# Fused patch embedding, attention and quantized feed-forward: where two value products and one diagonal bank stand in a head's chunks

## The chip, the cores and the metric

One core of a Trainium2 chip runs the whole kernel in one launch. The metric is the device time of that launch in microseconds, the median of several runs. TensorE is PE in the profile (PEld is its weight load), VectorE is DVE, ScalarE is ACT, GpSimd is POOL, SyncE is SP and SPq is its DMA queue.

## The reference, cut to what matters

```python
h = tok(x, conv_w, conv_b, pos_table)              # 8 images, 1024 patches of 768 values -> 192
h = concatenate([h, take(weight.T, x_txt)], axis=1)  # and 32 text tokens: S = 1056 rows an image
h = h + attn(layernorm(h)); h = h + ffn(layernorm(h))
# attention: 8 images x 12 heads, head width 8, causal
scores  = q @ k.T / sqrt(8)
scores  = scores * causal - 10000 * (1 - causal)
weights = softmax(scores)
ctx     = weights @ v                              # then W_back, W_proj, b_proj
```

The change touches attention alone: for each of the 96 heads, causal scores over 1056 rows, their softmax, and the product with the values.

## The kernel before, in words

There are three stages: embedding and projection (to about 277 us of the profile), attention (277 to about 960 us), and output projection with the feed-forward part.

In attention each head's scores are computed twice.

**Row scores** (`row_scores(u, n)`, bank n of head u) find the maximum of each query row. A head has ten banks of 512 score columns in an order given by the table `BANKS`: two diagonal banks (`DIAG`), each of which holds four 128x128 diagonal blocks and gets two masks (L1396 four times, L1399 of 512 columns, L1402 of 256: 1280 streamed columns), and eight banks for the four pairs of query tiles (7 with 0, 6 with 1, and so on), one of four blocks (`FOUR`, 512 columns) and one of three (`REST`, 384 columns) for each pair, all by L1419. DVE reads each bank with one reduction: L1060 for a diagonal bank, L1066 for the others. The banks live in four PSUM banks in turn: `claim` makes PE wait until DVE has read the bank of four uses ago. Right after its first diagonal bank DVE also does `best_of_blocks` of the head before (L1045). Every fourth head (u divisible by 4, called a text head here) has three more banks for the text queries (`text_scores`, L1381 to L1388), which stand behind the bank of index `TEXT_AFTER` = 1 and are read by L1055 and L1057.

**Scores** (`scores(seq, n)`, chunk n of head seq) are computed again, transposed and with the maxima subtracted inside the product (L1458, masks L1464). Ten chunks of 512 columns (the last of 288) cover key tiles 8 (the text), 7, 6, down to 0. Three PSUM banks hold chunks in turn: chunk n waits until ACT has done the exponentials of chunk n-3 (`exp_done`). ACT does one exponential a chunk (L920) into the SBUF buffer `w32`.

**Value products** (`times_v(seq, j)`, L1487, fp32) multiply key tile j's exponentials with the values, into one PSUM bank; with tile j they have read all of its exponentials. `AV_AFTER` puts tiles 8 to 4 behind chunk 5 and tiles 3, 2 behind chunk 8 of the same head. `BEHIND_AFTER` puts tiles 1, 0, which need the last chunk's exponentials, behind a chunk of the next head. ACT copies the finished bank to SBUF (`av_out`, L848) behind its exponential of chunk 2 of the next head (`AV_OUT_AT`).

PE's instructions are written out in one order: chunk n of head seq is interleaved by column count (`in_turn`) with bank n of head seq+3 (`LEAD`). The two streams lie on different halves of the array's rows, so that they run side by side; the two streams of one chunk are both issued before the next chunk begins. The loop is:

```python
for n in range(NS2):
    in_turn(scores(seq, n), row_scores(u, n) if u < HEADS else keep_busy(seq, n))
    if seq:
        for j in BEHIND_AFTER.get(n, ()):
            times_v(seq - 1, j)
    if n == TEXT_AFTER and u % TEAM == 0 and u < HEADS:
        text_scores(u)
    for j in AV_AFTER.get(n, ()):
        times_v(seq, j)
```

ACT's loop waits, for each chunk, on `s2_done` and on the value products of the head before that still read the part of `w32` to be overwritten; behind chunk 9 it copies the row maxima of head seq+2 (L841). Every engine takes its instructions strictly in order.

Of the kernel before, what the change touches and what calls it, by code (L numbers as in the profile page):

```python
# [99 lines left out]
TEXT, TEXT_TEXT, DIAG, FOUR, REST = "text", "text by text", "diagonal", "four blocks", "the other blocks"  # L100
PAIRS = (7, 6, 5, 4)
LEAD = 3
TEAM = 4
AV_AFTER = {5: (8, 7, 6, 5, 4), 8: (3, 2)}
BEHIND_AFTER = {1: (1, 0)}
AV_OUT_AT = 2
HEADS = B * H
NBLK = NT * NT


BANKS = ((DIAG, 0), (DIAG, 1), *((kind, big) for big in PAIRS for kind in (FOUR, REST)), None)
TEXT_AFTER = 1


def uses_of(u):


    banks = [(u, x) for x in BANKS if x]
    if u % TEAM == 0:
# [86 lines left out]
def early_fusion_kernel(nc, xT, idx, conv_w, conv_b, pos, emb, w_attn, p_q, p_k, p_v, w_back, w_proj, b_proj,  # L206
# [9 lines left out]
    with ExitStack() as ctx:  # L216
# [718 lines left out]
        def _(dve):  # L935
# [101 lines left out]
            def best_of_blocks(u):  # L1037

                x = u % RING2
                dve.wait_ge(s1_read, NTH[u, BANKS[-2]] + 1)  # L1040
                if u >= RING2:
# [243 lines left out]
        def _(pe):  # L1285
# [139 lines left out]
            def row_scores(u, n):  # L1425

                if BANKS[n] and u < HEADS:
                    kind, which = BANKS[n]
                    if u % H == 0 and n == 0:
# [41 lines left out]
            def times_v(seq, j):  # L1471


                b, hh = divmod(seq, H)
                pe.wait_ge(exp_done, seq * NS2 + DONE_AT[j] + 1)
                if j == NT and seq:
                    pe.wait_ge(av_read, seq)
                value = vt[:, b % RING2, hh] if j == NT else vs[:, b % RING2, j // GRP, hh, j % GRP]
                for c in range(QT if j < NT else 1):
                    tiles = NTT - j if c == 0 else NT - j  # L1480
                    mine = w32[:, POFF[j]:POFF[j] + (P * tiles if j < NT else NTXT)]
                    if j < NT:
                        mine = mine.rearrange("p (t q) -> p t q", q=P)[:, :, QG * c:QG * c + QG]
                    place = avP[32 * c:32 * c + VW, QG * j:QG * (j + tiles)]
                    if j < NT:
                        place = place.rearrange("p (t q) -> p t q", q=QG)
                    last = mm(place, value, mine, start=j == (NT if c == 0 else NT - 1), stop=True, skip_group_check=True)  # L1487
                last.then_inc(av_step, 1)
# [147 lines left out]
            def in_the_tail(seq, n):  # L1636

                if seq == TAIL:
                    if n == 1:
                        sum_weights()  # L1640
                    if n in (2, 4, 6, 8):
                        spread_sums(0, n // 2 - 1)
                if seq == TAIL + 1 and n in (0, 2, 4):
                    project(n // 2)
                if seq == TAIL + 1 and n in (5, 6, 7, 8):
                    spread_sums(1, n - 5)
                if seq == HEADS - 1 and n == 0:
                    project_text(0, RING2)
                if seq == HEADS - 1 and n in (3, 5, 7):
                    project(CGRP + n // 2 - 1)  # L1650
                if seq == HEADS - 1 and n == 9:
                    tokens_across(0)
# [8 lines left out]
            for seq in range(HEADS):  # L1661
                u = seq + LEAD
# [5 lines that stand above are left out]
# [4 lines left out]
                    in_the_tail(seq, n)  # L1672
            for n in sorted(BEHIND_AFTER):
                for j in BEHIND_AFTER[n]:
                    times_v(HEADS - 1, j)
# [64 lines left out]
```

## Time and profile before

| | us |
|---|---|
| median of 3 runs | 1241.19 |
| lowest and highest | 1237.16, 1248.36 |
| the profiled execution, its own time | 1244.4 |
| its span | 1242.6 |

| engine | busy us | share of the span |
|---|---|---|
| PE | 1111.7 | 89% |
| PEld | 735.9 | 59% |
| DVE | 988.5 | 80% |
| ACT | 789.3 | 64% |
| POOL | 282.8 | 23% |

A share is an average over three stages. PE's busy time counts each matmul from its issue to its modelled end, which lies behind the streaming of its columns, so that an array which waits for a few tenths of a us still looks busy. The starts of instructions are therefore what to read in the timelines.

### The profile page before, as it was taken

What the parts mean: (1) busy time and instruction counts of PE and PEld (TensorE: products, weight loads), DVE (VectorE), ACT (ScalarE), POOL (GpSimd) and SP (SyncE); (2) the same over time, 40 slices, a digit from 0 to 9 for tenths busy, and PEclk for the clock granted to TensorE, in tenths of its full rate; (3) what the DMA queues carried; (4) which work ended last, traced back from release to release, by engine and by line L of the source; (5) the groups of instructions that cost most, each with busy time, mean ns of one, the idle gap of its engine ahead of it and who ended that gap; (6) DMA issues with size and microseconds to landing.
All of it is one profiled execution on the core that took longest, in us unless ns stands there. A gap on an engine that the chain in (4) does not pass through costs nothing.

```text
span 1242.6 us, 39265 instructions
## 1 busy us (share of the span) xinstructions
PE 1111.7 (89%) x15183; PEld 735.9 (59%) x15183; DVE 988.5 (80%) x2266; ACT 789.3 (64%) x1595; POOL 282.8 (23%) x901
## 2 busy tenths in 40 slices
PE   5869999989999999999999999999988877775775
PEld 5758888854555555555555555555554455554554
DVE  2435555549998988999889898898994899999995
ACT  0212112213888887888888788888874787785784
POOL 5001000111122122121221212212110334433451
PEclk9789999986999999999999999999998899998998
DMA  9356787731422403314133042240410111220101
GB/s 276 79 155 193 209 215 225 214 104 30 83 51 46 92 24 69 69 32 87 43 58 80 19 88 55 44 89 27 115 50 9 39 58 55 90 67 24 55 29 30
DMA packets 84718, 104.94 MB, mean 84 GB/s; under 512 B 18200, under 2 KB 72633, under 8 KB 82587
## 3 DMA queue, kind: packets, MB, share of 16 engines
q1 hardware_dynamic: 84450, 102.39, 32.4%
q8 instruction: 115, 1.88, 0.7%
q14 instruction: 57, 0.47, 0.1%
q0 software_dynamic: 96, 0.20, 0.0%
HBM read 64.03 MB, written 37.81 MB: 82 GB/s over the span
## 4 chain that ended last, share of the span: by engine, by line
PE 65%; DVE 23%; issue 6%; DMA 2%; SPq 2%; ACT 1%; POOL 1%; DVEq 0%; ACTq 0%; POOLq 0%
PE psum L1487 21%; PE psum L1458 12%; PE psum L1293 9%; PE psum L1325 4%; DVE blocks L1066 4%; PE psum L1464 3%; PE psum L1419 3%; DVE shared L1159 3%; DVE textmax L1055 3%; DVE shared L1180 2%; PE psum L1396 2%; PE psum L1331 2%; PE psum L1402 2%; DVE shared L1187 1%; PE psum L1399 1%
## 5 line engine op out<-in xcount | busy, mean ns | idle before, releaser
L920 ACT ACTIVATE shared<-psum 128x512 f32<-128x512 f32 x960 | 505.4, 583 | 135.5 <-PE psum L1464 112.3
L1066 DVE TENSOR_REDUCE blocks<-psum 128x4 f32<-128x512 f32 (+1 forms) x768 | 423.0, 616 | 51.8 <-PE psum L1419 51.8
L1458 PE MATMUL psum<-qs,ks 51*128 51x512 bf16 (+7 forms) x1728 | 327.5, 279 | 9.6
L1487 PE MATMUL psum<-shared,vs 128*9 128x160 f32 (+8 forms) x6144 | 284.3, 295 | 0.0
L1419 PE MATMUL psum<-ks,qs 51*128 51x512 bf16 (+1 forms) x960 | 223.2, 324 | 6.4 <-DVE textmax L1055 6.1
L1464 PE MATMUL psum<-below,halves 64*128 64x64 bf16 (+3 forms) x1920 | 206.7, 195 | 0.0
L1458 PEld LDWEIGHTS psum<-qs,ks 51*128 51x128 bf16 x1728 | 128.5, 94 | 129.9 <-ACT shared L920 77.3
L1487 PEld LDWEIGHTS psum<-shared,vs 128*9 128x9 f32 x6144 | 131.2, 90 | 73.3 <-issue 50.0
L1464 PEld LDWEIGHTS psum<-below,halves 64*128 64x128 bf16 x1920 | 149.2, 95 | 25.9 <-issue 0.7
L1293 PE MATMUL psum<-shared 128*128 128x192 f32 x768 | 138.3, 339 | 21.4 <-DMA shared<-in_xT 18.0
L1293 PEld LDWEIGHTS psum<-shared 128*128 128x128 f32 x768 | 131.8, 200 | 21.9 <-issue 21.8
L1060 DVE TENSOR_REDUCE blocks<-psum 128x4 f32<-128x512 f32 x192 | 131.9, 687 | 2.0 <-PE psum L1402 1.8
L742 POOL COPY nmsort<-nmax 128x4 f32<-128x4 f32 x96 | 17.9, 186 | 449.0 <-DVE nmax L1045 448.6
L972 DVE TENSOR_TENSOR shared<-psum,shared 128x192 f32<-128x192 f32 x64 | 22.7, 357 | 110.6 <-PE psum L1293 110.1
L1419 PEld LDWEIGHTS psum<-ks,qs 51*128 51x128 bf16 x960 | 76.3, 94 | 21.8 <-DVE textmax L1055 11.7
L858 ACT ACTIVATE shared<-psum,dq 128x768 f32<-128x768 f32 x66 | 59.5, 902 | 39.8 <-PE psum L1559 38.5
L815 ACT COPY shared<-psum 96x512 f32<-96x512 f32 (+1 forms) x34 | 17.7, 570 | 98.1 <-PE psum L1316 98.1
L1396 PE MATMUL psum<-ks,qs 51*128 51x128 bf16 x768 | 75.4, 219 | 1.1 <-ACT shared L822 1.0
L1399 PE MATMUL psum<-above,halves 64*128 64x512 bf16 x192 | 74.3, 387 | 0.0
L1180 DVE SCALAR_TENSOR_TENSOR shared<-shared,q,g2b 128x768 f32<-128x768 f32 x66 | 66.5, 1011 | 1.1 <-POOL q L792 0.7
L1325 PE MATMUL psum<-shared,wqkv 97*96 97x512 f32 (+3 forms) x136 | 65.0, 624 | 2.3 <-ACT shared L815 2.3
L1573 PE MATMUL psum<-identf,shared 128*128 128x128 f32 x396 | 58.5, 286 | 7.2 <-ACT shared L874 4.7
(156 smaller groups left out, 1692.4 us busy)
## 6 DMA issues: line engine op xcount, KB each, us to landing
shared<-in_xT SPq DMA_DIRECT2D x15, 1536.0 KB, 8.6
context<-av SPq DMA_DIRECT2D x96, 118.1 KB, 1.9
qs<-q_parts SPq DMA_DIRECT2D x96, 99.0 KB
ks<-k_parts SPq DMA_DIRECT2D x96, 99.0 KB
embedded<-shared SPq DMA_DIRECT2D x16, 384.0 KB, 9.2
shared<-embedded SPq DMA_DIRECT2D x8, 768.0 KB, 5.1
q_parts<-shared SPq DMA_DIRECT2D x16, 288.0 KB, 2.7
k_parts<-shared SPq DMA_DIRECT2D x16, 288.0 KB, 3.7
```

The lines of the kernel that those rows point to most:

```text
L920: nc.scalar.activation(w32[:, n * BANK:n * BANK + CHUNK_W[n]], s2P[(seq * NS2 + n) % RING3][:, 0:CHUNK_W[n]], ACT.Exp).then_inc(exp_done, 1)
L1060: nc.vector.tensor_reduce(ends, by_block.rearrange("p (i e) k -> p i e k", e=2), AX_X, ALU.max, negate=True).then_inc(s1_read, 1)
L1066: nc.vector.tensor_reduce(blocks[:, x, at:at + many], by_block[:, 0:many], AX_X, ALU.max, negate=True).then_inc(s1_read, 1)
L1180: nc.vector.scalar_tensor_tensor(out=wC[:, n % RING2], in0=gl[:, g % RING2, k], scalar=q2[:, g, k:k + 1], in1=g2b[:], op0=ALU.mult, op1=AL ...
L1293: last = mm(convP[t % RING2], xt[:, half, k, t * P:t * P + P], convw[:, k, :], start=k == 0, stop=k == KT - 1)
L1325: last = mm(qkP[which][:, 0:cols], wqkv[0:DH + a, a, which, :], zT[0:DH + a, a, 0:cols], start=a == 0, stop=a == 1)
L1396: mm(place[:, P * i:P * i + P], q[:, P * t:P * t + P], kk[:, P * t:P * t + P], start=i == 0, stop=True, skip_group_check=True)
L1399: mm(place, halves[half:half + HALF, 1:3].rearrange("p a c -> p (a c)"), above[half:half + HALF], start=False, stop=True, skip_group_check ...
L1419: last = mm(place[:, at:at + hi - lo], q[:, P * t:P * t + P], kk[:, lo:hi], start=True, stop=True, skip_group_check=True)
L1458: last = mm(place[:, at:at + w], kk[:, keys], q[:, P * j + a:P * j + a + w], start=True, stop=True, skip_group_check=True)
L1464: last = mm(place[:, at:at + wide], halves[half:half + HALF, rows[0]:rows[1]].rearrange("p a c -> p (a c)"), below[half:half + HALF, first ...
L1487: last = mm(place, value, mine, start=j == (NT if c == 0 else NT - 1), stop=True, skip_group_check=True)
```

## The change

Three lines of tables:

```diff
-BEHIND_AFTER = {1: (1, 0)}
+BEHIND_AFTER = {2: (1, 0)}
...
-BANKS = ((DIAG, 0), (DIAG, 1), *((kind, big) for big in PAIRS for kind in (FOUR, REST)), None)
+PAIR_USES = tuple((kind, big) for big in PAIRS for kind in (FOUR, REST))
+BANKS = ((DIAG, 0), *PAIR_USES[0:2], (DIAG, 1), *PAIR_USES[2:], None)
```

The value products of tiles 1 and 0 stand behind chunk 2 of the next head. The banks of a head come as DIAG 0, FOUR 7, REST 7, DIAG 1, FOUR 6, REST 6 and so on. `TEXT_AFTER`, `AV_OUT_AT`, `LEAD` and the two rings keep their values, so the text banks now stand behind FOUR 7, ahead of REST 7. Line numbers behind the tables grow by one. No instruction is added, removed or resized.

PE in an ordinary head before, from the last mask of bank 0 to chunk 2 (L1396, L1399, L1402 are a diagonal bank, L1419 another bank, L1458 and L1464 a chunk, L1487 a value product):

```order
L1402 MATMUL psum<-above,halves 128x4x64
L1458 MATMUL psum<-qs,ks 128x384
L1396 MATMUL psum<-ks,qs 128x128 x3
L1464 MATMUL psum<-below,halves 128x32
...
L1399 MATMUL psum<-above,halves 128x512
L1464 MATMUL psum<-below,halves 128x64
L1464 MATMUL psum<-below,halves 128x128
L1402 MATMUL psum<-above,halves 128x4x64
L1487 MATMUL psum<-shared,vs 9x256
...
L1458 MATMUL psum<-qs,ks 128x416
L1419 MATMUL psum<-ks,qs 128x512
```

The same place in the changed kernel, from chunk 2 on (L1459 and L1465 are a chunk, L1420 a bank, L1397, L1400, L1403 a diagonal bank, L1488 a value product):

```order
L1459 MATMUL psum<-qs,ks 128x416
L1420 MATMUL psum<-ks,qs 128x384
...
L1465 MATMUL psum<-below,halves 128x96
L1488 MATMUL psum<-shared,vs 9x256
...
L1459 MATMUL psum<-qs,ks 128x512
L1397 MATMUL psum<-ks,qs 128x128 x4
L1465 MATMUL psum<-below,halves 128x32
L1400 MATMUL psum<-above,halves 128x512
L1403 MATMUL psum<-above,halves 128x4x64
L1459 MATMUL psum<-qs,ks 128x64
```

The value products have moved from behind chunk 1 to behind chunk 2, and the second diagonal bank from chunk 1 to chunk 3, directly behind them.

DVE's reads in a text head of the changed kernel (L1061 a diagonal bank, L1046 `best_of_blocks`, L1067 the other banks, L1056 and L1058 the text banks):

```order
L1061 TENSOR_REDUCE blocks<-psum 128x2x2
L1046 TENSOR_REDUCE nmax<-blocks 128x8
L1067 TENSOR_REDUCE blocks<-psum 128x4
L1056 TENSOR_REDUCE textmax<-psum 128x1 x2
L1058 TENSOR_REDUCE textmax<-psum 128x1
L1067 TENSOR_REDUCE blocks<-psum 128x3
L1061 TENSOR_REDUCE blocks<-psum 128x2x2
```

Before, both diagonal banks came first, then the text banks, then the eight others; now the text banks stand between the first FOUR and the first REST.

## Rows read from the trace of the kernel before

**Rows 1.** Stretch of 100 us in mid attention: engine busy us, PEclk, DMA share, GB/s.
```profile
500.00:600.00 100.00, 97.54 (x1921) 57.42 (x1921) 89.91 (x178) 82.65 (x180) 20.75 (x109) 1.00 0.31 65
```

**Rows 2.** Costliest groups: line, engine, op, shapes, count | busy us, mean ns | idle before, releasers.
```profile
L920 ACT ACTIVATE shared<-psum 128x512 f32<-128x512 f32 x960 | 505.4, 583 | 135.5 <-PE psum L1464 112.3 <-PE psum L1458 16.7
...
L1458 PEld LDWEIGHTS psum<-qs,ks 51*128 51x128 bf16 x1728 | 128.5, 94 | 129.9 <-ACT shared L920 77.3 <-issue 31.8
```

**Rows 3.** Timeline of ACT, an ordinary head: start us, duration us, instruction, [idle before].
```profile
595.72 1.08 ACT L920 ACTIVATE shared<-psum 128x512 f32<-128x512 f32 x2
597.70 0.60 ACT L920 ACTIVATE shared<-psum 128x512 f32<-128x512 f32 x1 [0.90 <-PE psum L1464]
598.19 0.39 ACT L848 COPY av<-psum 105x288 f32<-105x288 f32 x1
```

**Rows 4.** Timeline of PE, the same head, chunk 0 to the next head's chunk 0.
```profile
594.99 0.22 PE L1396 MATMUL psum<-ks,qs 51*128 51x128 bf16 x1
...
595.43 0.27 PE L1402 MATMUL psum<-above,halves 64*128 64x256 bf16 x1
...
595.53 0.32 PE L1458 MATMUL psum<-qs,ks 51*128 51x384 bf16 x1
...
595.82 0.24 PE L1464 MATMUL psum<-below,halves 64*128 64x64 bf16 x2
595.99 0.27 PE L1402 MATMUL psum<-above,halves 64*128 64x256 bf16 x1
596.18 1.08 PE L1487 MATMUL psum<-shared,vs 128*9 128x256 f32 x16
597.20 0.35 PE L1458 MATMUL psum<-qs,ks 51*128 51x416 bf16 x1
...
597.50 0.38 PE L1458 MATMUL psum<-qs,ks 51*128 51x512 bf16 x1
...
597.75 0.38 PE L1458 MATMUL psum<-qs,ks 51*128 51x64 bf16 x2
...
598.35 0.32 PE L1458 MATMUL psum<-qs,ks 51*128 51x352 bf16 x1
...
598.76 0.20 PE L1487 MATMUL psum<-shared,vt 128*9 128x32 f32 x1
...
601.51 0.22 PE L1396 MATMUL psum<-ks,qs 51*128 51x128 bf16 x1
```

**Rows 5.** Timeline of DVE, the same head.
```profile
595.75 0.69 DVE L1060 TENSOR_REDUCE blocks<-psum 128x4 f32<-128x512 f32 x1
...
596.49 0.68 DVE L1060 TENSOR_REDUCE blocks<-psum 128x4 f32<-128x512 f32 x1
597.63 2.22 DVE L1066 TENSOR_REDUCE blocks<-psum 128x4 f32<-128x512 f32 x4 [0.46 <-PE psum L1419]
```

**Rows 6.** Timeline of PE, the text head that begins at 601.51.
```profile
602.71 1.08 PE L1487 MATMUL psum<-shared,vs 128*9 128x256 f32 x16
603.72 0.62 PE L1381 MATMUL psum<-ks,qtext 128*64 128x512 bf16 x4
...
604.41 0.35 PE L1458 MATMUL psum<-qs,ks 51*128 51x416 bf16 x1
...
605.52 0.39 PE L1419 MATMUL psum<-ks,qs 51*128 51x512 bf16 x1 [0.26 <-DVE textmax L1055]
...
606.20 0.20 PE L1487 MATMUL psum<-shared,vt 128*9 128x32 f32 x1
...
608.96 0.22 PE L1396 MATMUL psum<-ks,qs 51*128 51x128 bf16 x1
```

**Rows 7.** Timeline of DVE, the same text head.
```profile
603.01 0.68 DVE L1060 TENSOR_REDUCE blocks<-psum 128x4 f32<-128x512 f32 x1
604.17 1.29 DVE L1055 TENSOR_REDUCE textmax<-psum 128x1 f32<-128x512 f32 x2 [0.48 <-PE psum L1381]
...
605.48 4.33 DVE L1066 TENSOR_REDUCE blocks<-psum 128x4 f32<-128x512 f32 x8
```

## The prediction

> **What bounds the kernel now.** I read the busy shares by stretch first. In mid attention PE is busy 97.5 of 100 us at a granted clock of 1.00, the upper level of 2.4 GHz, DVE 90 and ACT 83 [rows 1]. None of these says which one limits, since a PE that waits a little still shows as busy, so I went to the costliest groups for their waits. ACT's exponentials stood idle 135.5 us, nearly all of it for scores, and the weight loads of the scores stood 77.3 us behind those same exponentials [rows 2]. Each of the two engines waits for the other once a head: that is a loop, and the timelines of one head show it.
>
> PE starts chunk 0 at 594.99, chunk 1 at 595.53 and the value products of tiles 1 and 0 at 596.18; chunk 2 begins at 597.20, chunk 3 at 597.50, chunk 4 at 597.75 [rows 4]. Chunk 5 begins at 598.35. Its 704 streamed columns and the step to the value products take 0.41 us (598.35 to 598.76), and 0.09 of that is the step (below), so a chunk of 704 columns costs 0.32. Chunk 4 also has 704 columns and was through at 597.75 + 0.32 = 598.07: PE stood 0.28 us. What it waited for is the exponential of chunk 2, which ran from 597.70 to 598.30 because ACT had been idle for 0.90 us, until PE had got through two diagonal banks and the value products to chunk 2 [rows 3]. Then both have work in store until the next head. The ordinary head's period is 601.51 - 594.99 = 6.52 us [rows 4], the text head's 608.96 - 601.51 = 7.45 [rows 4, 6].
>
> DVE has less to do than that: from the start of the first diagonal read to the second 0.74, then 0.68, then 4.33 for the eight others [rows 5, 7], some 5.7 us a head after taking out their overlap; in a text head three more reads in 605.48 - 604.17 = 1.31 us [rows 7], so 7.0. ACT is further from its limit. So PE's order of work, plus its one wait a head, sets the time.
>
> **The change, step by step, ordinary head.** I count from the start of chunk 0 to the start of chunk 5, which is 3.36 us before. Afterwards:
> - Chunk 0 with the first diagonal bank: unchanged, 0.54.
> - Chunk 1 now has FOUR 7 (512 columns) beside its 832 columns of scores and masks, so the scores set its length. Their last two masks stand at 595.82, the second about 0.03 later with 128 columns (0.05 at 2.4 GHz): 595.90 - 595.53 = 0.37, against 0.65 before [rows 4].
> - Chunk 2 with REST 7: 0.30 as before (597.20 to 597.50).
> - The step to the value products: the last mask before them starts at 595.99 with 256 columns (0.11), they start at 596.18, so 0.09 [rows 4]. Then 1.02 for the products (596.18 to 597.20), the same instructions as before.
> - Chunk 3 with the second diagonal bank. No row shows this pair, so I bound it. In chunk 0 the next chunk's first matmul starts 0.10 behind the start of L1402 (595.43, 595.53), because it lies on the other half of the array and need not wait for the columns of the last mask. L1402 starts 0.44 behind the first block. Chunk 3's scores have but 544 columns (0.23), so the diagonal bank's issue sets it: at least 0.44, at most 1280 columns, 0.54. It is nearest to chunk 0's row without that chunk's own score tail: I take 0.45.
> - Chunk 4: 0.32.
>
> The sum is 0.54 + 0.37 + 0.30 + 0.09 + 1.02 + 0.45 + 0.32 = 3.09, if PE need not wait. It need not: ACT goes from the exponentials of chunks 0 and 1 straight to chunk 2, whose scores are there at about 596.4, and ends it at about 597.3; chunk 5 asks for it at 594.99 + 3.09 = 598.08, some 0.7 later. Gain: 3.36 - 3.09 = 0.27 us. Put another way: the wait of 0.28 goes, and chunks 0 to 3 with the step grow from 1.74 (597.75 - 594.99 less the products' 1.02) to 1.75, or to 1.84 if chunk 3 costs all its 1280 columns.
>
> What is behind stays in step. The copy L848 now waits for the value products behind chunk 2, with the exponential of chunk 3 behind it on ACT: products end at about 597.35 (596.30 + 1.02 and the drain), the exponential of chunk 2 ends about then too, so ACT loses almost nothing, and chunk 3's scores are there only at about 597.7. Chunk 6 needs that exponential, done at about 598.35, and stands behind five tiles' products that only start at 598.49. The first of these, tile 8's, needs the copy, done near 597.75. The part of `w32` that chunk 5's exponential overwrites was read 1 us before. DVE reads DIAG 0 at 595.75, FOUR 7 at 596.49, REST 7 at about 597.10, is free at 597.56, and then waits for DIAG 1: its L1402 starts at 597.32 + 0.44 = 597.76, and DVE's read begins 0.32 behind L1402 (595.43, 595.75) [rows 4, 5], 598.08. That is an idle stretch of 0.52, where there was one of 0.46; 5.7 + 0.5 leaves it just inside the new period of 6.25.
>
> **Text head.** Before, value products run from 602.71 to 603.72, then the text banks to 604.41, where chunk 2 begins, and chunk 4 waits for DVE until 605.52 [rows 6]. Afterwards: chunk 1 ends at 601.51 + 0.54 + 0.37 = 602.42, 0.09 to the text banks, 0.69 for them (603.72 to 604.41): 603.20. REST 7 then claims the bank of the use four ago, FOUR 7, which DVE reads in the slot of 603.01 to 603.69 [rows 7]; the text banks stand between. So PE waits 0.5 for it: REST 7 at 603.72, 0.16 for 384 columns, 0.09, products at 603.97 to 604.99, then 0.45, 0.32 and 0.41 to the next products at 606.17, where they stood at 606.20. The wait moves from chunk 4 to chunk 2, and the gain is 0.03. Bounds: if DVE's 7.0 us became the only limit, 7.45 - 7.0 = 0.45 gained; if the new wait of 0.5 came on top, 0.5 lost.
>
> TensorE's switch between array shapes is priced above at 0.09 by a row [rows 4]. The Trainium skill (TensorEngine Tiling (Array Packing), Tiling Modes, key properties) says that changing the tiling mode drains the engine, and this speaks against the change in text heads: products and text banks, neighbours before, are now parted by chunk 2, four switches where there were three. By the row that is 23 x 0.09 = 2.1 us, which the sum holds; without such a drain the gain would be 21.7 in place of 19.6.
>
> **Sum.** Heads 0 to 92 carry banks of head seq+3: 23 of them text heads, 70 ordinary. 70 x 0.27 + 23 x 0.03 = 18.9 + 0.7 = 19.6 us. The three heads of row scores ahead have only their order changed, under DVE's reads; the last three heads wait on other things. Nothing changes in the first and third stage. The profiled execution took 1244.4, so 1224.8 by its own time; it stood 3.2 above the median of the runs shown, so 1241.2 - 19.6 = 1221.6 against those.
>
> **The rivals.**
> - Overlap fails: chunk 3 costs the full 0.54, and text heads pay part of the wait of 0.5. 70 x 0.18 = 12.6, less 23 x 0.25 = 5.8: gain 7, 1234. For it: no row has this pair. Against: chunk 0's row shows the next chunk starting before the mask's columns are through.
> - DVE's limit in text heads: with the wait at chunk 4 gone they come down towards 7.0: 10 us more, 1212. Against: DVE starves in front of DIAG 1 there too.
> - It does nothing: the wait only changes place, as in text heads, and ordinary heads wait as long elsewhere, at chunk 7 or 8 for DVE. 1241. Against: in the schedule above nothing that PE waits for is late by its place.
> - Slower: DVE starves. Under the value products it had DIAG 1 to read (0.68) and now has only FOUR 7 and REST 7 from before them, and DIAG 1 comes behind. Its period is 5.7 plus its idle time. It decides once the idle stretch before DIAG 1 passes 0.8, that is if the products end 0.3 later than I have them; at 1.0 the period is 6.7, 70 x 0.2 = 14 us more, 1255. For it: DVE has the least room afterwards. Against: the idle comes to 0.52.
>
> **How the numbers follow.** Forecast 0.64, failed overlap 0.16, DVE's limit 0.07, nothing 0.08, slower 0.05. The likeliest time is 1221.6, rounded to 1221.5. The unknown costs: chunk 3 from 0.44 to 0.54 (0.7 us better, 6.3 worse), text heads from 10 better to 12 worse, the runs' own spread of some 4 us up or down. Both ends together would be 1207 to 1244; I keep 1210 to 1236, which takes in the two nearest rivals. About 1% is what a measurement of this kernel can tell from no change. Faster by over 1% is below 1228.8: the forecast, DVE's limit and a little of the first rival, 0.73. Within 1%: 0.21. Slower: 0.06.
>
> **What would show it.** Right: in ordinary heads ACT's idle stretch of 0.90 before chunk 2 is gone and a shorter one of about 0.3 stands before chunk 3; chunk 5 starts without a wait, about 3.09 behind chunk 0; the period is near 6.25; DVE idles 0.5 before the second diagonal read. In text heads REST 7 waits for a read of L1067 and the period is about 7.4. Wrong: chunk 4 starting 0.54 or more behind chunk 3, a period of ordinary heads above 6.4, a granted clock below 1.00 in mid attention, or waits on DVE at chunks 6 to 9.

## The result and the profile after

| | before | changed |
|---|---|---|
| median us | 1243.29 (4 runs) | 1209.07 (4 runs) |
| lowest to highest | 1237.16 to 1248.36 | 1208.77 to 1209.95 |
| span of the profiled execution | 1242.6 | 1208.1 |
| ordinary head, us | 6.52 | 6.11 |
| text head, us | 7.45 | 7.31 |
| heads 0 to 92 together, us | 628.9 | 596.3 |

The ratio is 0.9728, with a 95% interval of 0.9681 to 0.9775. The change is faster by 2.7%; the forecast was 1221.5 with a range of 1210 to 1236, so it ran 12 us under the forecast and 1 us under the range: 34.2 us gained, where 19.7 had been forecast. The periods are medians over heads 4 to 91 of the distance from one head's first exponential to the next's. The 34.5 us of the spans are 32.6 us in heads 0 to 92, 4.3 us in what is ahead of them (297.7 against 293.4 us) and -2.5 in what is behind (316.0 against 318.5). The last two are scatter: two more profiles of the changed kernel have 296.1 and 296.0 ahead, 315.5 and 321.1 behind, and 596.0 and 596.1 for the heads.

The busy shares of the changed kernel in the same 100 us of mid attention, to be set beside [rows 1]:

```profile
500.00:600.00 100.00, 99.47 (x2006) 60.60 (x2008) 93.34 (x187) 87.72 (x186) 22.07 (x116) 1.00 0.26 53
```

The costliest groups that answer to [rows 2] (line numbers are one higher), with the diagonal reads:

```profile
L921 ACT ACTIVATE shared<-psum 128x512 f32<-128x512 f32 x960 | 503.7, 578 | 71.8 <-PE psum L1459 35.8 <-PE psum L1465 32.8
...
L1459 PEld LDWEIGHTS psum<-qs,ks 51*128 51x128 bf16 x1728 | 134.4, 94 | 111.9 <-ACT shared L921 73.0 <-issue 26.6
...
L1061 DVE TENSOR_REDUCE blocks<-psum 128x4 f32<-128x512 f32 x192 | 132.9, 692 | 38.4 <-PE psum L1403 38.3
```

ACT's idle time fell from 135.5 to 71.8 us. The wait of the scores' weight loads for ACT hardly did (77.3 to 73.0), so it is no measure of what was lost. Part of it stands where the array is busy with other work, as in this row of the kernel before, whose 0.48 us lie under the value products that stream until 597.20:

```profile
597.20 0.09 PEld L1458 LDWEIGHTS psum<-qs,ks 51*128 51x128 bf16 x1 [0.48 <-ACT shared L920]
```

DVE's idle time has moved to the second diagonal bank, as forecast. The clock stayed at 1.00.

ACT in an ordinary head, against [rows 3]:

```profile
389.66 1.57 ACT L921 ACTIVATE shared<-psum 128x512 f32<-128x512 f32 x3
391.40 0.40 ACT L849 COPY av<-psum 105x288 f32<-105x288 f32 x1 [0.17 <-PE psum L1488]
391.71 1.65 ACT L921 ACTIVATE shared<-psum 128x512 f32<-128x512 f32 x3
393.63 2.02 ACT L921 ACTIVATE shared<-psum 128x512 f32<-128x512 f32 x4 [0.27 <-PE psum L1459]
...
395.77 1.57 ACT L921 ACTIVATE shared<-psum 128x512 f32<-128x512 f32 x3
```

The exponentials of chunks 0, 1 and 2 now run without a gap; the 0.90 us are gone, 0.17 stand before the copy and 0.27 before chunk 6 (393.63). The period is 395.77 - 389.66 = 6.11.

PE in the same head, against [rows 4]:

```profile
388.93 0.22 PE L1397 MATMUL psum<-ks,qs 51*128 51x128 bf16 x1
...
389.47 0.32 PE L1459 MATMUL psum<-qs,ks 51*128 51x384 bf16 x1
...
389.85 0.38 PE L1459 MATMUL psum<-qs,ks 51*128 51x416 bf16 x2
...
390.23 1.08 PE L1488 MATMUL psum<-shared,vs 128*9 128x256 f32 x16
391.25 0.39 PE L1459 MATMUL psum<-qs,ks 51*128 51x512 bf16 x1
...
391.48 0.38 PE L1400 MATMUL psum<-above,halves 64*128 64x512 bf16 x1
391.50 0.38 PE L1459 MATMUL psum<-qs,ks 51*128 51x64 bf16 x2
391.70 0.27 PE L1403 MATMUL psum<-above,halves 64*128 64x256 bf16 x1
...
391.81 0.31 PE L1459 MATMUL psum<-qs,ks 51*128 51x352 bf16 x1
...
392.28 0.20 PE L1488 MATMUL psum<-shared,vt 128*9 128x32 f32 x1
```

Chunk 0 takes 0.54, chunk 1 0.38, chunk 2 with the step 0.38, the products 1.02: each within 0.01 of its term. Chunk 3 takes 0.25 (391.25 to 391.50), where the forecast had 0.45. The row to look at is 391.50: it is chunk 4's first matmul, 64 columns. In the order of issue it stands behind L1403, yet L1403 starts 0.20 us after it. L1403 waits on its own half of the array for L1400's 512 columns, and the score matmul, for the other half, goes past it. "Every engine takes its instructions strictly in order", as the section on the kernel before puts it, is therefore too strong for the start of PE's matmuls. From the end of the products to the next products it is 392.28 - 391.25 = 1.03 us, where the forecast had 0.45 + 0.32 + 0.41 = 1.18. Of the 0.20 that chunk 3 saves, chunk 5 with the step gives 0.06 back (392.28 - 391.81 = 0.47, not 0.41), since the bank half is by then the later one: its last matmul starts at 392.14, the scores' last at 392.06.

DVE in the same head, against [rows 5]:

```profile
389.70 0.69 DVE L1061 TENSOR_REDUCE blocks<-psum 128x4 f32<-128x512 f32 x1
...
390.43 1.15 DVE L1067 TENSOR_REDUCE blocks<-psum 128x4 f32<-128x512 f32 x2
392.01 0.69 DVE L1061 TENSOR_REDUCE blocks<-psum 128x4 f32<-128x512 f32 x1 [0.44 <-PE psum L1403]
```

It idles 0.44 ahead of the second diagonal bank; the forecast had 0.52.

### The profile page after: what moved, and what is told of

Its sections match the earlier page's. It is cut to its first block, busy times and chain, and to the rows that moved or that the text cites. A ratio compares the mean times of both kernels' runs of the same rounds, so it can differ in the third digit from the quotient of the medians.

```text
span 1208.1 us, 39265 instructions
## 1 busy us (share of the span) xinstructions
PE 1089.0 (90%) x15183; PEld 735.7 (61%) x15183; DVE 981.8 (81%) x2266; ACT 800.4 (66%) x1595; POOL 282.8 (23%) x901
## 4 chain that ended last, share of the span: by engine, by line
PE 60%; DVE 26%; issue 7%; DMA 2%; SPq 2%; ACT 1%; POOL 1%; DVEq 0%; ACTq 0%; POOLq 0%
PE psum L1488 19%; PE psum L1459 11%; PE psum L1294 9%; DVE blocks L1067 8%; PE psum L1326 4%; PE psum L1420 4%; PE psum L1465 3%; DVE shared L1160 3%; DVE shared L1181 2%; PE psum L1332 2%; PE psum L1397 2%; DVE blocks L1061 2%; DVE shared L1188 1%; DVE bnC L1124 1%; DVE rsums L1087 1%
## 5 line engine op out<-in xcount | busy, mean ns | idle before, releaser
L921 ACT ACTIVATE shared<-psum 128x512 f32<-128x512 f32 x960 | 503.7, 578 | 71.8 <-PE psum L1459 35.8
L1067 DVE TENSOR_REDUCE blocks<-psum 128x4 f32<-128x512 f32 (+1 forms) x768 | 426.2, 615 | 0.0
L1459 PE MATMUL psum<-qs,ks 51*128 51x512 bf16 (+7 forms) x1728 | 325.4, 279 | 0.1
L1488 PE MATMUL psum<-shared,vs 128*9 128x160 f32 (+8 forms) x6144 | 284.2, 295 | 0.0
L1420 PE MATMUL psum<-ks,qs 51*128 51x512 bf16 (+1 forms) x960 | 227.7, 321 | 2.7
L1465 PE MATMUL psum<-below,halves 64*128 64x64 bf16 (+3 forms) x1920 | 206.6, 195 | 0.0
L1459 PEld LDWEIGHTS psum<-qs,ks 51*128 51x128 bf16 x1728 | 134.4, 94 | 111.9 <-ACT shared L921 73.0
L1488 PEld LDWEIGHTS psum<-shared,vs 128*9 128x9 f32 x6144 | 131.0, 90 | 56.3 <-issue 26.1
L1465 PEld LDWEIGHTS psum<-below,halves 64*128 64x128 bf16 x1920 | 150.3, 94 | 24.5 <-issue 0.7
L1061 DVE TENSOR_REDUCE blocks<-psum 128x4 f32<-128x512 f32 x192 | 132.9, 692 | 38.4 <-PE psum L1403 38.3
L1294 PE MATMUL psum<-shared 128*128 128x192 f32 x768 | 136.5, 337 | 23.1 <-DMA shared<-in_xT 19.7
L1420 PEld LDWEIGHTS psum<-ks,qs 51*128 51x128 bf16 x960 | 83.4, 94 | 21.9 <-DVE blocks L1067 10.6
L1397 PE MATMUL psum<-ks,qs 51*128 51x128 bf16 x768 | 76.2, 221 | 1.1 <-ACT shared L823 1.0
L1400 PE MATMUL psum<-above,halves 64*128 64x512 bf16 x192 | 74.3, 387 | 0.0
```

Source lines behind the costliest of these rows:

```text
L921: nc.scalar.activation(w32[:, n * BANK:n * BANK + CHUNK_W[n]], s2P[(seq * NS2 + n) % RING3][:, 0:CHUNK_W[n]], ACT.Exp).then_inc(exp_done, 1)
L1061: nc.vector.tensor_reduce(ends, by_block.rearrange("p (i e) k -> p i e k", e=2), AX_X, ALU.max, negate=True).then_inc(s1_read, 1)
L1067: nc.vector.tensor_reduce(blocks[:, x, at:at + many], by_block[:, 0:many], AX_X, ALU.max, negate=True).then_inc(s1_read, 1)
L1294: last = mm(convP[t % RING2], xt[:, half, k, t * P:t * P + P], convw[:, k, :], start=k == 0, stop=k == KT - 1)
L1397: mm(place[:, P * i:P * i + P], q[:, P * t:P * t + P], kk[:, P * t:P * t + P], start=i == 0, stop=True, skip_group_check=True)
L1400: mm(place, halves[half:half + HALF, 1:3].rearrange("p a c -> p (a c)"), above[half:half + HALF], start=False, stop=True, skip_group_check ...
```

## The experiments

Two questions were open: which of the two edits brings the gain, and why chunk 3 with its diagonal bank costs so little. The theory to test: the array's two halves stream their matmuls independently, one going past the other's, and what is exposed is only what a semaphore wait or the next value products cut off. Its rivals are named in each expectation.

| run | products behind chunk | second diagonal in chunk | text banks | ordinary | text | median us | ratio to before |
|---|---|---|---|---|---|---|---|
| before | 1 | 1 | after 1, behind products | 6.52 | 7.45 | 1243.29 | |
| changed | 2 | 3 | after 1 | 6.11 | 7.31 | 1209.07 | 0.9728 (0.9681 to 0.9775) |
| k0 | 2 | 3 | after 1 | 6.11 | 7.31 | 1210.26 | 0.9707 (0.9646 to 0.9769) |
| e1 | 2 | 1 | after 1 | 6.14 | 7.28 | 1214.84 | 0.9726 (0.9674 to 0.9779) |
| e2 | 1 | 3 | after 1, behind products | 6.34 | 7.26 | 1226.22 | 0.9821 (0.9776 to 0.9867) |
| e3 | 3 | 3 | after 1 | 6.52 | 7.97 | 1254.55 | 1.0056 (1.0029 to 1.0082) |
| e4 | 2 | 3 | after 2, ahead of products | 6.11 | 7.30 | 1213.34 | 0.9744 (0.9688 to 0.9801) |
| e5 | 2 | 3 | after 2, behind products | 6.11 | 7.13 | 1205.87 | 0.9706 (0.9649 to 0.9764) |
| e6 | 2 | 1 | after 2, ahead of products | 6.14 | 7.22 | 1212.15 | 0.9754 (0.9687 to 0.9822) |
| e7 | 2, not interleaved | 3 | after 1 | 6.26 | 7.73 | 1231.91 | 0.9894 (0.9862 to 0.9926) |
| k1 | 2 | 3 | after 1 | 6.11 | 7.31 | 1211.08 | 0.9726 (0.9683 to 0.9768) |
| e9 | as e5 | | | 6.11 | 7.13 | 1211.77 | 0.9723 (0.9695 to 0.9750) |
| e8 | 2 | 5 | after 1 | 6.11 | 7.31 | 1211.63 | 0.9726 (0.9691 to 0.9762) |
| e10 | 3 | 1 | after 1 | 6.20 | 7.58 | 1223.38 | 0.9824 (0.9727 to 0.9921) |

Each ratio is to runs of the kernel before in the same set. Whole-kernel medians of one kernel differ by a few us from one set of runs to the next; the head periods repeat to 0.01 us, so they are what tells the kernels apart.

### The changed kernel again, and its two edits alone

> The changed kernel once more, as the base for the others on one chip. Both theories: about 1209, ordinary heads 6.11 us, text heads 7.31 us, as in its first profile.

It came out so: 6.11 and 7.31.

```diff
 # e1: the kernel before, with
-BEHIND_AFTER = {1: (1, 0)}
+BEHIND_AFTER = {2: (1, 0)}
```

> Only the value products move behind chunk 2; both diagonal banks stay in chunks 0 and 1. Theory A (the wait for the exponential of chunk 2 is what the change removes, and the products' new place alone removes it): ordinary heads: chunks 0 to 2 and the step 0.54 + 0.75 + 0.09 = 1.38, products 1.02, then 0.25 + 0.30 + 0.41, so 3.36 from chunk 0 to the products of tile 8, where the changed kernel has 3.39: period 6.1. Text heads: the second diagonal bank is there to read while the products run, so DVE does not idle: 7.1. Total 70 x 0.42 + 23 x 0.35 = 37 us under the kernel before, about 1206. Theory B (the separation of the diagonal banks carries a good part of the gain, since it gives DVE's reads room): ordinary heads at 6.3 or more, total 1220 or more.

```diff
 # e2: the changed kernel, with
-BEHIND_AFTER = {2: (1, 0)}
+BEHIND_AFTER = {1: (1, 0)}
```

> Only the order of the banks changes; the value products stay behind chunk 1. Theory A: chunk 1 gets shorter (0.65 to 0.38 + 0.09), so chunk 2 comes 0.2 us earlier, but the exponential of chunk 2 is still held up by the products and chunk 5 still waits some 0.26 us for it: period 6.29, text heads about 7.36; total 18 us under the kernel before, about 1225. Theory B: the wait before chunk 5 is gone and the period is near the changed kernel's 6.11; total 1212.

Moving the products alone takes 0.38 us off an ordinary head, reordering the banks alone 0.18, both together 0.41. e1 missed its expectation for text heads (7.28, not 7.1) and is 34 us under the kernel before of its set, where 37 had been expected: in its text heads FOUR 7 starts only 0.35 us behind chunk 2 (589.49 and 589.14), when DVE's read of the second diagonal bank (588.75 + 0.68) is over. e2 was expected at 6.29 and 7.36 and came out at 6.34 and 7.26. In text heads each edit alone does better (0.17 and 0.19 off) than both together (0.14). PE in e1:

```profile
581.11 0.22 PE L1396 MATMUL psum<-ks,qs 51*128 51x128 bf16 x1
...
582.52 1.09 PE L1487 MATMUL psum<-shared,vs 128*9 128x256 f32 x16
583.54 0.39 PE L1458 MATMUL psum<-qs,ks 51*128 51x512 bf16 x1
...
584.50 0.20 PE L1487 MATMUL psum<-shared,vt 128*9 128x32 f32 x1
```

Chunk 0 to the products is 1.41 here and 1.30 in the changed kernel, because both diagonal banks lie ahead of the products; from the products' end to the next products it is 0.96 against 1.03. The order of the banks only deals the bank columns out between two stretches, and is worth 0.03 an ordinary head once the products stand behind chunk 2. In e2, by contrast, the wait is still there; ACT and then PE:

```profile
581.98 0.60 ACT L921 ACTIVATE shared<-psum 128x512 f32<-128x512 f32 x1 [0.71 <-PE psum L1465]
```

```profile
581.48 0.35 PE L1459 MATMUL psum<-qs,ks 51*128 51x416 bf16 x1
...
582.04 0.38 PE L1459 MATMUL psum<-qs,ks 51*128 51x64 bf16 x2
...
582.63 0.32 PE L1459 MATMUL psum<-qs,ks 51*128 51x352 bf16 x1
```

Chunk 4 starts at 582.04 and costs some 0.3, but chunk 5 only begins at 582.63, just after the exponential of chunk 2 (581.98 + 0.60). That is the wait of 0.28 of the kernel before, unchanged; what e2 gains is a shorter chunk 1. So in ordinary heads the wait is removed by the products' new place alone.

### The diagonal bank: where its columns lie bare

```diff
 # e3: the changed kernel, with
-BEHIND_AFTER = {2: (1, 0)}
-AV_OUT_AT = 2
+BEHIND_AFTER = {3: (1, 0)}
+AV_OUT_AT = 3
```

> The banks as in the changed kernel, but the value products, and ACT's copy, one chunk later, behind chunk 3 with the second diagonal bank. Theory A (the two halves of the array take their matmuls independently, so that in the changed kernel the diagonal bank's columns beyond chunk 3's own are streamed beside chunks 4 and 5; products use all rows and cannot start before them): chunk 3 now costs its full 1280 columns and the step, 0.54 + 0.09 in place of 0.26 + 0.09: ordinary heads at 6.11 + 0.14 (0.28, less what chunk 5's end gives back) to 6.39, text heads longer, some 7.5 or more; total 1222 to 1235. Theory of the forecast (issue in order; the diagonal bank costs 0.45 in chunk 3 already): only 0.09 more, 6.2.

Slower than the top of that expectation: 6.52 us an ordinary head, 1254.55. PE in e3, then ACT:

```profile
601.65 0.38 PE L1459 MATMUL psum<-qs,ks 51*128 51x416 bf16 x2
...
602.12 0.39 PE L1459 MATMUL psum<-qs,ks 51*128 51x512 bf16 x1
602.12 0.39 PE L1397 MATMUL psum<-ks,qs 51*128 51x128 bf16 x4
...
602.77 1.09 PE L1488 MATMUL psum<-shared,vs 128*9 128x256 f32 x16
```

```profile
601.46 2.07 ACT L921 ACTIVATE shared<-psum 128x512 f32<-128x512 f32 x4
```

Chunk 2 starts at 601.65 and needs 0.30 without the step (597.20 to 597.50 in the kernel before), but chunk 3 starts at 602.12: it waits for the exponential of chunk 0, which starts at 601.46 and takes 0.60. The diagonal bank needs nothing from ACT, DVE had read its place in PSUM by 601.58, and its half of the array was free from 601.79, behind REST 7; it is issued behind that wait and starts with it, at 602.12. From there its 1280 columns and the step take 0.65 to the products, where the 544 columns of chunk 3's own scores need 0.23. In the changed kernel the products lie between chunks 2 and 3, and the same wait is long over. To part the two causes, e10 took the kernel before with the products behind chunk 3, where of the banks only REST 7 is behind that wait:

```diff
 # e10: the kernel before, with
-BEHIND_AFTER = {1: (1, 0)}
-AV_OUT_AT = 2
+BEHIND_AFTER = {3: (1, 0)}
+AV_OUT_AT = 3
```

> The kernel before with the value products and ACT's copy behind chunk 3, the banks in their old order. In the run with products behind chunk 3 and the banks apart, chunk 3 waited for the exponential of chunk 0 and the diagonal bank was issued behind that wait. Theory A (a wait on a semaphore holds everything behind it on both halves, so that the 1280 columns of the diagonal bank then lie bare ahead of the products): with only REST 7 behind that wait, chunk 0 to products takes 1.38 + 0.25 + 0.09 = 1.72 us in place of 2.03, ordinary heads 6.2. Theory B (products one chunk later cost 0.4 us whatever bank stands in chunk 3): 6.5.

6.20 us, as the theory has it:

```profile
586.06 0.22 PE L1396 MATMUL psum<-ks,qs 51*128 51x128 bf16 x1
...
587.44 0.39 PE L1458 MATMUL psum<-qs,ks 51*128 51x512 bf16 x1
...
587.77 1.08 PE L1487 MATMUL psum<-shared,vs 128*9 128x256 f32 x16
```

Chunk 0 to products is 1.71 us; in e3 it is 2.03 (from 600.74). Chunk 3 still starts only at 587.44, but from there to the products it is 0.33, not 0.65.

```diff
 # e8: the changed kernel, with
-BANKS = ((DIAG, 0), *PAIR_USES[0:2], (DIAG, 1), *PAIR_USES[2:], None)
+BANKS = ((DIAG, 0), *PAIR_USES[0:4], (DIAG, 1), *PAIR_USES[4:], None)
```

> The changed kernel with the second diagonal bank in chunk 5, the last ahead of the products of tiles 8 to 4, in place of chunk 3. Theory A (each half of the array streams its own matmuls and reaches past the other's, so that between two sets of products only the longer half's columns count, wherever the diagonal bank stands: 2176 columns of banks beside 1952 of scores in chunks 3 to 5): ordinary heads 6.11 to 6.2. Theory B (a diagonal bank costs little in chunk 3 only because two more chunks stand between it and the products; in chunk 5 its columns beyond the chunk's own are exposed): chunk 5 takes 0.54 in place of 0.32 and ordinary heads 6.3 or more.

6.11: it makes no difference in which of chunks 3 to 5 the diagonal bank stands, even directly ahead of the products:

```profile
580.98 0.39 PE L1420 MATMUL psum<-ks,qs 51*128 51x512 bf16 x1
...
581.37 0.27 PE L1397 MATMUL psum<-ks,qs 51*128 51x128 bf16 x2
...
581.81 0.27 PE L1403 MATMUL psum<-above,halves 64*128 64x256 bf16 x1
582.01 0.20 PE L1488 MATMUL psum<-shared,vt 128*9 128x32 f32 x1
```

The bank half streams 512 + 384 + 1280 = 2176 columns, 0.91 us at 2.4 GHz, and goes through without a hole: from 580.98 to the products is 1.03, as in the changed kernel, of which 0.09 is the step. Here the longer half's sum counts, not the longest of each chunk.

```diff
 # e7: the changed kernel, with
-                    in_turn(scores(seq, n), row_scores(u, n) if u < HEADS else keep_busy(seq, n))
+                    in_turn(scores(seq, n))
+                    in_turn(row_scores(u, n) if u < HEADS else keep_busy(seq, n))
```

> The changed kernel, but in each chunk all matmuls of the scores are issued first and then all of the bank, in place of by turns. Theory A (the two halves of the array take their matmuls each in its own order, and PE reaches past a matmul whose half is busy): some overlap stays, the bank of one chunk running beside the scores of the next; ordinary heads between 6.3 and 7.5. Theory of the forecast (issue strictly in order, a matmul waits for every earlier one to have started): the scores of a chunk and its bank still overlap only at their seam: 1.7 us or more on top, over 7.8.

6.26, only 0.15 more than interleaved, and just outside what either theory had: the reach past the other half is longer than I thought. Text heads lose more, 0.42 (7.73). The reach isn't without end, since chunk 0's bank, issued behind eleven matmuls of the scores, starts 0.37 us after the first of them, with only the last three still to start:

```profile
588.50 0.18 PE L1459 MATMUL psum<-qs,ks 51*128 51x32 bf16 x1
...
588.87 0.23 PE L1397 MATMUL psum<-ks,qs 51*128 51x128 bf16 x1
```

How far it reaches in general was not measured.

### Text heads

Here the changed kernel's text banks part FOUR 7 from REST 7. PE, then DVE, against [rows 6, 7]:

```profile
402.92 0.35 PE L1459 MATMUL psum<-qs,ks 51*128 51x416 bf16 x1
403.38 0.33 PE L1420 MATMUL psum<-ks,qs 51*128 51x384 bf16 x1
...
403.65 1.08 PE L1488 MATMUL psum<-shared,vs 128*9 128x256 f32 x16
404.66 0.39 PE L1459 MATMUL psum<-qs,ks 51*128 51x512 bf16 x1
...
405.70 0.20 PE L1488 MATMUL psum<-shared,vt 128*9 128x32 f32 x1
```

```profile
402.65 0.68 DVE L1067 TENSOR_REDUCE blocks<-psum 128x4 f32<-128x512 f32 x1
```

REST 7 starts at 403.38, when the read of FOUR 7 (402.65 + 0.68) is over. Three ways round it:

```diff
 # e5 and e9: the changed kernel, with
-TEXT_AFTER = 1
+TEXT_AFTER = 2
 # e4: the changed kernel with this and the following; e6: both in e1
+                    if n == TEXT_AFTER and u % TEAM == 0 and u < HEADS:
+                        text_scores(u)
                     if seq:
                         for j in BEHIND_AFTER.get(n, ()):
                             times_v(seq - 1, j)
-                    if n == TEXT_AFTER and u % TEAM == 0 and u < HEADS:
-                        text_scores(u)
```

> The changed kernel with the text banks also behind chunk 2, ahead of the value products. Theory A (text heads are held by PE's wait for a read, REST 7 for FOUR 7's, with only 4 banks in the ring): REST 7 no longer waits, but the third text bank is now the use four behind FOUR 7 and waits for its read, 0.4 us at the same place: text heads about 7.3 as before, total as the changed kernel's within 3 us. Theory B (what costs is that DVE stands idle ahead of the second diagonal bank, and the text reads would fill this): text heads near DVE's 7.0, total 6 to 7 us less. Ordinary heads 6.11 in both.

> The changed kernel with the text banks behind the value products of chunk 2. Theory A: no bank is claimed while its read is far off until chunk 4; DVE idles 0.2 ahead of the first text read, then its 7.0 us of reads bind: text heads 7.15 to 7.2, total 3 us under the changed kernel. Theory B (the idle time ahead of the second diagonal bank is what costs): 7.0. Ordinary heads 6.11 in both.

> Both diagonal banks in chunks 0 and 1 as in the kernel before, products behind chunk 2, text banks behind chunk 2 and ahead of the products. Ordinary heads 6.14 as in the run of the products alone. Text heads: DVE has diagonal 1, FOUR 7 and three text banks to read while the products run, so it does not idle: 7.0 against 7.28. Total 3 us above to 5 us below the changed kernel.

e4 came out at 7.30: the wait only changed banks, and is now the third text bank's for FOUR 7's read (it starts at 588.68, when that read, 587.94 + 0.68, is over). e5 came out at 7.13, with DVE's reads close together. DVE in e5:

```profile
582.62 1.15 DVE L1067 TENSOR_REDUCE blocks<-psum 128x4 f32<-128x512 f32 x2
583.88 1.29 DVE L1056 TENSOR_REDUCE textmax<-psum 128x1 f32<-128x512 f32 x2
585.09 0.18 DVE L1058 TENSOR_REDUCE textmax<-psum 128x1 f32<-128x32 f32 x1
585.19 0.68 DVE L1061 TENSOR_REDUCE blocks<-psum 128x4 f32<-128x512 f32 x1
585.79 3.31 DVE L1067 TENSOR_REDUCE blocks<-psum 128x4 f32<-128x512 f32 x6
589.01 0.69 DVE L1061 TENSOR_REDUCE blocks<-psum 128x4 f32<-128x512 f32 x1
```

The row that begins at 582.62 ends at 583.77, 0.1 ahead of the text reads, and from there every row begins before the one ahead of it has ended: DVE itself is the limit of this head.

e6 missed (7.22, not 7.0): DVE still idled 0.25 us in front of FOUR 5. I had looked at DVE's floor alone and not at when PE gets there with 0.7 us of text banks and a wait for the diagonal bank's read on its own path. To see whether e5 is a better kernel, and not only a better text head:

> The changed kernel, the base for the next two. 1208 to 1211; ordinary heads 6.11, text heads 7.31.

> The changed kernel with the text banks behind the value products of chunk 2, once more, to set it beside the changed kernel on one chip. 23 x (7.31 - 7.13) = 4 us less: 1204 to 1207. If the 1205.9 of its first runs was chance, the same as the changed kernel.

The text head's 7.13 repeats, and heads 0 to 92 take 593.9 us in place of 596.1, 2.2 us less where 4 had been expected. The whole time doesn't show it: 1211.77 against 1211.08 on one chip, where 1204 to 1207 had been expected, after 1205.87 in the set before. 2 us are under what the other stages scatter. So e5 beats the changed kernel in the stretch where it differs, and no measurement here shows that the launch is shorter.

## Why the prediction was right or wrong

**Right: what bounded the kernel.** The loop of PE and ACT through chunk 2's exponential was there in ordinary heads. e1 and e2 show it from both sides: the products' place alone removes the wait before chunk 5, the order of the banks alone leaves it.

**Right: chunks 0 to 2, the step and the products.** 0.54, 0.38, 0.38 with the step, 1.02, against 0.54, 0.37, 0.39 and 1.02.

**Wrong: chunk 3 with the diagonal bank.** The step that failed is the bound: "at least 0.44, at most 1280 columns, 0.54. It is nearest to chunk 0's row without that chunk's own score tail: I take 0.45". Measured were 0.25 for chunk 3, and 1.03 in place of 1.18 for all up to the products. I had read chunk 0's row as if chunk 1 had waited for L1402 to start [rows 4]; what it had waited for was chunk 0's own scores, which happened to end there. In the kernel before they run from 595.03, and their last pieces stand right ahead of chunk 1's 595.53:

```profile
595.03 0.18 PE L1458 MATMUL psum<-qs,ks 51*128 51x32 bf16 x1
...
595.45 0.18 PE L1458 MATMUL psum<-qs,ks 51*128 51x32 bf16 x1
595.48 0.20 PE L1464 MATMUL psum<-below,halves 64*128 64x32 bf16 x2
```

Chunk 5 began 2.88 us behind chunk 0, not 3.09, and none of the prediction's signs of being wrong looked to this side. That a matmul for one half goes past an earlier one for the other is in the changed kernel's rows at 391.50 and 391.70, and e8 and e7 show it from two more sides. The Trainium skill (TensorEngine Tiling (Array Packing), Tiling Modes, key properties) says that tiles operate independently and run matmuls in parallel, and the trace agrees: 2176 bank columns beside 1952 score columns took 1.03 us with the step, where the 4128 one after the other would take 1.72 at 2.4 GHz.

In the sum: 70 ordinary heads gained 0.41, not 0.27, which is 28.7 in place of 18.9; 23 text heads gained 0.14, not 0.03, 3.2 in place of 0.7. Together 31.9, beside 32.6 us measured in the stretch and 19.6 forecast. The lower bound of the range had the same fault: it held chunk 3 at no less than 0.44.

**Text heads: the mechanism right, the size off.** REST 7 waits for the read of FOUR 7, as forecast: chunk 2 begins at 402.92 and its bank at 403.38, 0.46 later, where the forecast had 0.5. The text heads' extra 0.11 is chunk 3 again: from the products' end to the next products it is 405.70 - 404.66 = 1.04, where the forecast had 1.18, and the stretch from chunk 0 to the products gives 0.04 back (403.65 - 401.15 = 2.50, forecast 2.46).

**Right in the main: what follows on ACT and DVE.** The copy cost ACT 0.17, chunk 6 didn't wait for its exponential, DVE idled 0.44 before the second diagonal bank, forecast at 0.52. Of the idle stretch of about 0.3 that ACT was to have before chunk 3, only 0.17 came, ahead of the copy. PE's switch of array shape costs what its row said: the gap ahead of the products is 0.09 in the changed kernel and in e8, which agrees with the drain that the Trainium skill (TensorEngine Tiling (Array Packing), Tiling Modes, key properties) states; this trace puts it at that price.

**The rivals.** "Overlap fails" was the wrong way round: the overlap was better than taken. "It does nothing" and "slower" didn't happen. "DVE's limit in text heads" has the nearest time, 1212, but not the cause: it took its 10 us from text heads at 7.0, and they came out at 7.31, with DVE idle for 0.34 us before the second diagonal bank (405.43); 9.8 of the 12.3 us that were missing came from ordinary heads (70 x 0.14), 2.5 from text heads. In e5 DVE's limit was reached, at 7.13. e3 shows that a slower version was near: one chunk further, and the whole gain is gone, by a wait I had on no list, chunk 3's for the exponential of chunk 0, with the diagonal bank issued behind it.

## What to carry to other kernels

Where two streams lie on different halves of the array, count each half's columns from one full-width operation to the next and take the larger sum; where a big bank stands among them doesn't matter, unless a semaphore wait or a full-width operation comes between. The runs show this for chunks 3 to 5. Where the pieces are small the sum of columns is too low: in chunks 0 to 2 of the changed kernel the scores' 992 + 832 + 672 columns would be 1.04 us at 2.4 GHz, and 1.30 - 0.09 = 1.21 passed; a 32-column matmul alone takes 0.03 (595.45 to 595.48 above) where its columns need 0.013. When a full-width block can be moved, put it where the engine behind PE still has work in store, ahead of nothing that feeds it, and look at which wait the next chunk then meets. Before a row is used as a bound, find out which of the instructions ahead of it the row really waited for.

## What the runs showed of the hardware that I had not expected

A matmul for one half of the array starts ahead of an earlier-issued one for the other half: 0.20 us ahead in the changed kernel, and issuing the streams one after the other costs only 0.15 us an ordinary head (e7). No run shows a semaphore wait being passed: in e3 the diagonal bank, whose half was free, stood with the scores until 602.12. A stretch that looked 97.5% busy on PE had 0.28 us of wait in 6.52, and the profile's waits of weight loads for ACT (77.3 and 73.0 us) hardly told the kernel with that wait from the one without.
